# GpSimd's state drives in one instruction each, and one more of them per sequence

## The chip, the cores and the metric

The kernel runs on one core of a Trainium2 chip. The metric is the device time of one execution in microseconds (us), as the median of several runs.

## The reference, cut to what matters

A float32 input of four sequences of 512 positions and 128 channels passes through four residual stages: an attention of RWKV kind, a gated feed-forward block, a Mamba block, and the same feed-forward block again. The change lies in the Mamba block's recurrence. It has 256 inner channels and 16 states for each:

```python
def step(h, inp):
    u_t, dt_t, b_t, c_t = inp
    h = jnp.exp(dt_t[..., None] * A) * h + (dt_t * u_t)[..., None] * b_t[:, None, :]
    y = jnp.einsum('bds,bs->bd', h, c_t)
    return (h, y)
```

`b_t` and `c_t` have one number for each state and position, shared by all channels; `dt_t` and `u_t` have one for each channel and position.

## The kernel before, in words

Channels lie on the 128 partitions, in `DH = 2` halves h of 512 positions each, so that one tile of a sequence is 128x1024. Each engine has an instruction list of its own, in an order written out by hand, with semaphores between them; an instruction whose wait isn't met holds everything behind it on its engine.

After the three other stages (up to about 150 us) comes the state loop over 64 units n = 16 g + s: sequence g of 4, state s of 16. Sequences 1, 2 and 3 are units 16 to 31, 32 to 47 and 48 to 63. A unit has these steps:

- decay (ScalarE, line 884, two instructions): exp(dt times A) for the state, into one of two pairs of PSUM banks. It waits for the scan two units before.
- drive: dt times u (`DU`, 128x1024) times the state's row of b. Three of four units, n % 4 < 3, are driven by VectorE (line 1205): the row is first spread over the partitions by a matmul of TensorE ("spread", lines 532 and 537) into one PSUM bank, so that a spread waits for VectorE's drive before. Units with n % 4 == 3 (`APART`) are driven by GpSimd (line 1424), in two halves h, from a row that a DMA of the sync queue has spread into SBUF (`b_ring`, two rows).
- scan (VectorE, line 1217): the recurrence along the positions, into `state_ring[n % 4]`. It needs the drive, the decay and the weigh of unit n - 4.
- weigh (GpSimd, line 1409; VectorE does unit 63): the state times the row of c, which a DMA loads four units ahead (`c_ring`).
- sum ("total", TensorE, line 563, four matmul records): adds the weighed state into the sequence's output bank.

VectorE's order in iteration n: drive n (if it is its own), scan n - 1, then the extra work of that state: in s = 2 the gate of the sequence before (line 1226), in s = 8 the statistics of its last normalisation (lines 994, 998), in s = 9, 10, 11 of sequences 2 and 3 a hidden part of the last feed-forward block (line 1170).

TensorE's order in iteration n: the next spread (if unit n is driven by VectorE), sum n - 3, then that feed-forward block's matmuls of a sequence before: gate products (line 503) in s = 14, 15 and 0 of the next, up products (line 508) in s = 8, 9, 10, the down product (lines 514, 517) in s = 11. Its queue is in order: a sum whose weigh isn't done holds the spread behind it.

GpSimd's order in iteration n, before:

```python
if n < NS * B - 1:
    weigh(n)
if n % RING == APART and n + 1 < NS * B:
    drive_apart(n // RING + 1, 0)
if n % RING == 0 and n >= 1:
    drive_apart(n // RING, 1)
if g < B - 1 and s in (NS - 7, NS - 6):
    drive_input(g + 1, s - NS + 7)
if g >= 1 and s == RING * 2:
    last_root(g - 1)
```

`drive_input` (line 1398) makes a half of the next sequence's `DU` in s = 9 and s = 10. `last_root` is four small instructions on the statistics of VectorE (lines 1333, 1339, 1389, 1392), called the root group below.

The functions that the change touches, with what calls them:

Of the kernel before, what the change touches and what calls it, by code (L numbers as in the profile page):

```python
# [22 lines left out]
ALU = mybir.AluOpType  # L23
# [14 lines left out]
RANK, NS, TAPS = 8, 16, 4  # L38
RING = 4
APART = RING - 1  # L40
LAG = 3
TERMS = 6
SMALL = 5
# [8 lines left out]
SKIP = CONVB + DH  # L52
ALOG = SKIP + DH
NVEC = ALOG + DH * NS


def last_ffn(q, j, m=0):
# [19 lines left out]
def build(nc, x_in, vec_in, att_in, fkw_in, frw_in, fvw_in, ffn_in, inp_in, xpj_in, dtw_in, outp_in,  # L77
          ident_in, sel_in, out):
    with ExitStack() as ctx:
# [3 lines left out]
        def sem(name):  # L83
            return ctx.enter_context(nc.semaphore(name))
# [78 lines left out]
        term_ring = [SCR[:, 2 * (3 * RING + r):2 * (3 * RING + r) + 2, :] for r in range(RING)]  # L163
        term_ring += [XI[q][:, :, 0:T] for q in range(B - 2, B)]
        c_ring = [PP[r][:, 0:T] for r in range(RING)]
        b_ring = [XI[0][:, h, 0:T] for h in range(DH)]
        bank_y, bank_b, bank_f = PS[0], PA[1], PB[1]
        bank_o = [bank_f] * (B - 1)
        last_o, last_turned, last_downs = [PA[3], PB[3]], [PA[0], PB[0]], [PA[3], PB[3]]
# [52 lines left out]
            sem(n) for n in ("zeros_set", "b_spread", "decayed", "driven", "driven_apart", "scanned", "weighed",  # L222
                             "y_summed"))
        bc_stored = [sem(f"bc_stored{q}") for q in QS]
        c_loaded, b_loaded = [sem(f"c_loaded{r}") for r in range(RING)], [sem(f"b_loaded{r}") for r in range(2)]
        y_gated, o_out = sem("y_gated"), sem("o_out")

        x_view = x_in.rearrange("(q n p) c -> q p n c", q=B, p=P)
# [21 lines left out]
        @block.sync  # L250
        def _(sp):
            sp.dma_start(blocks(X[0][:, :]), x_view[0]).then_inc(x_loaded[0], 16)
            sp.dma_start(blocks(X[1][:, :]), x_view[1]).then_inc(x_loaded[1], 16)
            sp.dma_start(eye[:], ident_in).then_inc(loaded_m, 16)
            sp.dma_start(att[:], att_in).then_inc(loaded_a, 16)
            sp.dma_start(fkw[:], fkw_in).then_inc(loaded_f, 16)
            sp.dma_start(frw[:], frw_in).then_inc(loaded_f, 16)
            sp.dma_start(fvw[:], fvw_in).then_inc(loaded_f, 16)
            sp.dma_start(inp[:], inp_in).then_inc(loaded_s, 16)
            sp.dma_start(xpj[:], xpj_in).then_inc(loaded_s, 16)  # L260
            sp.dma_start(dtw[:], dtw_in).then_inc(loaded_s, 16)
            sp.dma_start(outp[:], outp_in).then_inc(loaded_s, 16)
            sp.dma_start(sel[:], sel_in[:, 0:NS, :]).then_inc(loaded_s, 16)
            for q in QS:
                sp.wait_ge(rows_taken, q + 1)
                sp.dma_start(bc_rows[q], U[q][32:32 + 2 * NS, :]).then_inc(bc_stored[q], 16)

            def store(q):
                sp.wait_ge(x_last, q + 1)
                sp.dma_start(out_view[q], blocks(X[q][:, :])).then_inc(out_stored, 16)  # L270

            def load_b(i):

                g, s = divmod(RING * i + APART, NS)
                if s == APART:
                    sp.wait_ge(bc_stored[g], 16)
                if i >= 2:
                    sp.wait_ge(driven_apart, i - 1)
                sp.dma_start(b_ring[i % 2], bc_rows[g][s:s + 1, :].to_broadcast([P, T])).then_inc(b_loaded[i % 2], 16)

            sp.wait_ge(conv_done, 1)
            load_b(0)
            for n in range(NS * B):
                g, s = divmod(n, NS)
                if n >= RING:
                    sp.wait_ge(weighed, n - RING + 1)
                sp.dma_start(c_ring[n % RING], bc_rows[g][NS + s:NS + s + 1, :].to_broadcast([P, T])).then_inc(c_loaded[n % RING], 16)
                if n % RING == 0 and n + RING < NS * B:
                    load_b(n // RING + 1)
                if n == NS * (B - 1):  # L290
                    store(0)
            for q in QS[1:B - 1]:
                store(q)
            for m in range(2):
                sp.wait_ge(x_last, B + m)
                sp.dma_start(half_view[m], blocks(half(X[B - 1], m))).then_inc(out_stored, 16)
            sp.wait_ge(out_stored, 16 * (B + 1))
# [3 lines left out]
        def _(pe):  # L301
# [219 lines left out]

            def drive_number(n):

                return APART * (n // RING) + n % RING

            def spread(n):

# [41 lines left out]
            spread(0)  # L569
            for n in range(NS * B):  # L570
                g, s = divmod(n, NS)
                ahead = n + 2 if n % RING == APART - 1 else n + 1
                if n % RING < APART and ahead < NS * B:
                    spread(ahead)
                if s == LAG:
                    begin_total(g)
                if n >= LAG:
                    total(n - LAG)
                for q in QS[1:]:
                    step = s - SPLIT_FROM - 2 * (q - 1)  # L580
                    if g == 0 and step == 1:
                        first_rest(q)
                    if g == 0 and step == 2:
                        second_rest(q)
                if g >= 2 and s == 0:
                    gate(g - 2, HJ - 1)
                if g == 1 and s == LAG + 1:
                    pe.wait_ge(stack3, B - 1)
                if g >= 1 and s in (LAG + 1, LAG + 3):
                    if g >= 2:  # L590
                        pe.wait_ge(gate_kept, HJ * (g - 1))
                    for k in range(2):
                        mamba_output(g - 1, s - LAG - 1 + k)
                if g >= 2 and 2 * RING <= s < 2 * RING + HJ:
                    pe.wait_ge(x_mamba, g)
                    up(g - 2, s - 2 * RING)
                if g >= 2 and s == 2 * RING + HJ:
                    down(g - 2)
                if g >= 1 and s == NS - 3:
                    if g >= 2:  # L600
                        pe.wait_ge(x_last, g - 1)
                    pe.wait_ge(x_mamba, g)
                    turn(5, g - 1)
                if g >= 1 and s >= NS - 2:
                    gate(g - 1, s - NS + 2)
# [40 lines left out]
            total(NS * B - 1)  # L646
            last_output(0)
            last_output(1)
            pe.wait_ge(driven, APART * NS * B // RING)
            for j in range(HJ):  # L650
                up(B - 2, j)
            last_turn(0)
# [318 lines left out]
        def _(dve):  # L971
# [226 lines left out]
                step(unit)  # L1198

            def drive(n):  # L1200
                d, r = APART * (n // RING) + n % RING, n % RING
                dve.wait_ge(b_spread, d + 1)
                if n >= RING:
                    dve.wait_ge(scanned, n - RING + 1)
                ve.tensor_tensor(drive_ring[r], DU[n // NS][:], bank_b.unsqueeze(1).to_broadcast([P, DH, T]),  # L1205
                                 ALU.mult).then_inc(driven, 1)

            def scan(n):
                i, r = divmod(n, RING)
                if r == APART:  # L1210
                    dve.wait_ge(driven_apart, i + 1)
                else:
                    dve.wait_ge(driven, APART * i + r + 1)
                dve.wait_ge(decayed, n + 1)
                if n >= RING:
                    dve.wait_ge(weighed, n - RING + 1)
                ve.tensor_tensor_scan(flat(state_ring[r]), flat(decay_ring[r % 2]), flat(drive_ring[r]), 0.0,  # L1217
                                      ALU.mult, ALU.add).then_inc(scanned, 1)
# [22 lines left out]
            for n in range(NS * B):  # L1241
                g, s = divmod(n, NS)
                if g >= 1 and s == 0:
                    dve.wait_ge(du_made, g)
                if n % RING != APART and n > 2:
                    drive(n)
                if n >= 1:
                    scan(n - 1)
# [76 lines left out]
        def _(pool):  # L1325
# [83 lines left out]
                gp.tensor_tensor(term_ring[n % TERMS], state_ring[r], c_ring[r].unsqueeze(1).to_broadcast([P, DH, T]),  # L1409
                                 ALU.mult).then_inc(weighed, 1)  # L1410

            def drive_apart(i, h):

                g = RING * i // NS
                if h == 0:
                    pool.wait_ge(b_loaded[i % 2], 16 * (i // 2 + 1))
                    if RING * i % NS == 0:
                        if g == 0:
                            pool.wait_ge(du_first, 1)
                        else:  # L1420
                            pool.wait_ge(du_made, g)
                if i >= 1 and h == 0:
                    pool.wait_ge(scanned, RING * i)
                made = gp.tensor_tensor(drive_ring[APART][:, h, :], DU[g][:, h, :], b_ring[i % 2], ALU.mult)  # L1424
                if h == DH - 1:
                    made.then_inc(driven_apart, 1)

            pool.wait_ge(xc_made, B)
            drive_apart(0, 0)
            drive_apart(0, 1)  # L1430
            for n in range(NS * B):
                g, s = divmod(n, NS)
                if n < NS * B - 1:
                    weigh(n)
                if n % RING == APART and n + 1 < NS * B:
                    drive_apart(n // RING + 1, 0)
                if n % RING == 0 and n >= 1:
                    drive_apart(n // RING, 1)
                if g < B - 1 and s in (NS - 7, NS - 6):
                    drive_input(g + 1, s - NS + 7)  # L1440
                if g >= 1 and s == RING * 2:
                    last_root(g - 1)
            for m in range(2):
                n = slice(m * (NB // 2), (m + 1) * (NB // 2))
# [59 lines left out]
```

## Time and profile before

| | us |
|---|---|
| median of 3 runs | 395.15 (394.89 to 396.56) |
| the profiled execution's own time | 395.38 |
| its span, first to last instruction | 393.6 |
| the state loop, first scan to end of last | 156.8 to 369.0 |

The span is what the trace covers; the execution's own time has 1.8 us around it. A row of a timeline has start and duration in us, engine, line, operation, output<-inputs, shapes, count, and in brackets the engine's idle time before it with what ended it. A row of stretches has start:end, length, and then for PE (matmul), PEld (weight load), DVE (VectorE), ACT (ScalarE) and POOL (GpSimd) busy us with the instructions counted in brackets; TensorE's granted clock as a share of full speed; the DMA engines' busy share; GB/s. A row of groups has busy us and mean ns of one, and the idle time before. A row of waits has who waited, for whom: us in all, times, longest.

### The profile page before, as it was taken

To read this page: it belongs to the slowest core of one execution; us is meant where nothing else is said; L and a number is where in the kernel's file an instruction comes from. 1 tells how busy PE (TensorE), PEld (TensorE's weight loads), DVE (VectorE), ACT (ScalarE), POOL (GpSimd) and SP (SyncE) were. 2 spreads that over 40 slices of the span, in tenths; PEclk is the share of its full clock that TensorE was granted. 3 is DMA by queue.
4 is the path that set the end of the run, shared out by engine and by line. 5 is a ranking of instruction groups with operands and counts; after the bars stand their busy time and mean duration, and the time that the engine had idled before them with its cause. 6 is when DMAs were issued, how large, how long until landed. Compare 5 with 4: busy or idle time off the path is not lost.

```text
span 393.6 us, 3989 instructions
## 1 busy us (share of the span) xinstructions
PE 341.5 (87%) x1220; PEld 177.0 (45%) x1220; DVE 330.0 (84%) x501; ACT 224.9 (57%) x352; POOL 251.6 (64%) x181
## 2 busy tenths in 40 slices
PE   0799999999999997599987886588979978889997
PEld 0343667777667432133322432233525324336366
DVE  6797897584567973959999999989999999999672
ACT  2599888853323988427543453658534666544511
POOL 4543562341224002549999998999999999988510
PEclk9999999999999998579999999999999999999999
DMA  8300000000000005213224432233332344313001
GB/s 258 113 0 1 2 0 2 2 2 0 0 2 1 0 13 163 89 57 91 96 80 124 114 110 91 70 107 110 114 98 82 108 116 120 111 54 108 0 0 55
DMA packets 17575, 26.19 MB, mean 67 GB/s; under 512 B 1801, under 2 KB 6418, under 8 KB 17554
## 3 DMA queue, kind: packets, MB, share of 16 engines
q1 hardware_dynamic: 16210, 24.79, 20.4%
q10 hardware_dynamic: 1344, 1.14, 1.0%
q8 instruction: 10, 0.16, 0.2%
q14 instruction: 11, 0.09, 0.1%
HBM read 24.61 MB, written 1.31 MB: 66 GB/s over the span
## 4 chain that ended last, share of the span: by engine, by line
PE 46%; DVE 21%; POOL 12%; issue 10%; ACT 9%; DMA 1%; POOLq 0%; DVEq 0%; ACTq 0%
DVE SCR L1217 13%; PE PS L315 8%; PE PS L322 7%; POOL SCR L1409 5%; ACT PS L884 5%; DVE SCR L1205 4%; PE PS L563 3%; PE PS L408 3%; POOL XI L1409 3%; PE PS L413 3%; POOL SCR L1424 3%; PE PS L517 2%; PE PS L369 2%; PE PS L370 2%; PE PS L309 2%
## 5 line engine op out<-in xcount | busy, mean ns | idle before, releaser
L1217 DVE TENSOR_TENSOR_SCAN SCR<-PS,SCR 128x1024 f32<-128x1024 f32 x64 | 144.9, 2278 | 3.5 <-ACT PS L884 2.4
L884 ACT ACTIVATE PS<-DT,nega 128x511 f32<-128x511 f32 x128 | 82.9, 680 | 77.0 <-DVE SCR L1217 76.7
L1409 POOL TENSOR_TENSOR SCR<-SCR,PP 128x1024 f32<-128x1024 f32 x43 | 101.4, 2368 | 10.9 <-DVE SCR L1217 10.9
L563 PE MATMUL PS<-SCR,eye 128*128 128x512 f32 x176 | 85.1, 607 | 5.3 <-POOL SCR L1409 5.2
L1205 DVE TENSOR_TENSOR SCR<-DU,PS 128x1024 f32<-128x1024 f32 x48 | 57.5, 1198 | 7.2 <-PE PS L532 5.6
L1424 POOL TENSOR_TENSOR SCR<-DU,XI 128x512 f32<-128x512 f32 x32 | 40.9, 1280 | 26.9 <-DMA XI<-bc_rows 26.9
L563 PEld LDWEIGHTS PS<-SCR,eye 128*128 128x128 f32 x176 | 32.7, 193 | 41.4 <-issue 29.9
L1409 POOL TENSOR_TENSOR XI<-SCR,PP 128x1024 f32<-128x1024 f32 x20 | 47.4, 2376 | 5.6 <-DVE SCR L1217 5.6
L563 PE MATMUL PS<-XI,eye 128*128 128x512 f32 x80 | 38.0, 598 | 1.2 <-POOL XI L1409 1.2
L1333 POOL TENSOR_SCALAR rstd<-moments 128x4 f32<-128x4 f32 x19 | 4.5, 237 | 44.0 <-DVE moments L998 43.2
L537 PE MATMUL PS<-H,sel 128*128 128x512 bf16 x36 | 13.9, 385 | 15.2 <-DVE SCR L1205 14.9
L1339 POOL TENSOR_TENSOR rstd<-rstd,power 128x4 f32<-128x4 f32 (+1 forms) x19 | 24.9, 1310 | 1.6
L532 PE MATMUL PS<-U,eye 16*128 16x512 f32 x24 | 16.2, 759 | 6.7 <-DVE SCR L1205 6.7
L563 PEld LDWEIGHTS PS<-XI,eye 128*128 128x128 f32 x80 | 14.8, 191 | 15.7 <-issue 12.4
L537 PEld LDWEIGHTS PS<-H,sel 128*128 128x128 bf16 x36 | 3.5, 96 | 35.3 <-DVE SCR L1205 34.8
L309 PE MATMUL PS<-eye,SCR 128*128 128x128 f32 x64 | 9.9, 282 | 9.4 <-DVE SCR L1010 9.4
L1010 DVE TENSOR_SCALAR SCR<-X,moments,rstd 128x128 f32<-128x128 f32 x48 | 15.6, 387 | 2.5 <-POOL rstd L1339 2.5
L1155 DVE SCALAR_TENSOR_TENSOR XC<-XI,vec,XC 128x512 f32<-128x512 f32 x24 | 16.7, 748 | 0.3
L994 DVE BATCH_NORM_STATS2 stats<-X 128x6 f32<-128x128 f32 x60 | 12.9, 276 | 3.2 <-DMA X<-in_x_dram 3.0
L322 PEld LDWEIGHTS PS<-fvw,SCR 128*128 128x128 f32 x128 | 14.8, 192 | 1.0 <-issue 1.0
L322 PE MATMUL PS<-fvw,SCR 128*128 128x128 f32 x128 | 14.9, 275 | 0.0
L315 PE MATMUL PS<-H,att 128*128 128x512 f32 x24 | 13.4, 640 | 1.6 <-ACT H L708 1.6
(182 smaller groups left out, 606.7 us busy)
## 6 DMA issues: line engine op xcount, KB each, us to landing
PP<-bc_rows SPq DMA_DIRECT2D x64, 256.0 KB, 3.1
XI<-bc_rows SPq DMA_DIRECT2D x16, 256.0 KB, 3.3
out_dram<-X SPq DMA_DIRECT2D x3, 256.0 KB, 3.6
ffn_int<-in_ffn_dram ACTq DMA_DIRECT2D x1, 576.0 KB, 8.4
X<-in_x_dram SPq DMA_DIRECT2D x2, 256.0 KB, 3.8
X<-in_x_dram ACTq DMA_DIRECT2D x2, 256.0 KB, 6.1
sel<-in_sel_dram SPq DMA_DIRECT2D x1, 512.0 KB
att<-in_att_dram SPq DMA_DIRECT2D x1, 256.0 KB, 6.5
```

Source lines behind the costliest of these rows:

```text
L309: last = nc.tensor.transpose(blocks(first_bank[k == 5][q])[:, n, :], blocks(src)[:, n, :], ident)
L315: last = mm(dst, w, src, start=(start and j == 0), stop=(j == len(terms) - 1), skip_group_check=True)
L322: last = mm(blocks(dst)[:, n, :], blocks(src)[:, n, :], w, start=(j == 0), stop=(j == len(srcs) - 1), skip_group_check=True)
L537: mm(bank_b, sel[:, s, :], ST[g], start=True, stop=True).then_inc(b_spread, 1)
L563: last = mm(bank_y[:, h, :], ident, term_ring[n % TERMS][:, h, :], start=False, stop=(n % NS == NS - 1), skip_group_check=True)
L884: last = activation(decay_ring[n % 2][:, h, 1:T], DT[g][:, h, 1:T], ACT.Exp, scale=nega[:, NS * h + s:NS * h + s + 1])
L1155: last = ve.scalar_tensor_tensor(out=XC[q][:, h, :], in0=XI[q][:, h, tap:tap + T], scalar=v(CONVW + TAPS * h + tap), in1=XC[q][:, h, :], o ...
L1205: ve.tensor_tensor(drive_ring[r], DU[n // NS][:], bank_b.unsqueeze(1).to_broadcast([P, DH, T]), ALU.mult).then_inc(driven, 1)
L1217: ve.tensor_tensor_scan(flat(state_ring[r]), flat(decay_ring[r % 2]), flat(drive_ring[r]), 0.0, ALU.mult, ALU.add).then_inc(scanned, 1)
L1339: gp.tensor_tensor(rstd[q][:, 0:m, :], rstd[q][:, 0:m, :], power[:, 0:m, :], ALU.pow).then_inc(rstd_made[k], 1)
L1409: gp.tensor_tensor(term_ring[n % TERMS], state_ring[r], c_ring[r].unsqueeze(1).to_broadcast([P, DH, T]), ALU.mult).then_inc(weighed, 1)
L1424: made = gp.tensor_tensor(drive_ring[APART][:, h, :], DU[g][:, h, :], b_ring[i % 2], ALU.mult)
```

## The change

GpSimd makes each of its drives in one instruction over both halves, right behind the weigh of the unit four before. State 9 of sequences 1 to 3 (units 25, 41 and 57) becomes a fifth drive of GpSimd; VectorE and the spreads leave it out, so VectorE makes 45 drives and GpSimd 19. The b rows get a ring of four, in what were the two halves of `XI[0]` and `XI[1]`, so the first load waits for two convolutions instead of one; the rows are issued seven units ahead of their unit. `last_root` is called in s = 7 instead of s = 8.

```diff
+EXTRA = 9
+ROWS = 4
+def is_apart(n):
+
+    return n % RING == APART or (n >= NS and n % NS == EXTRA)
+
+
+APART_UNITS = [n for n in range(NS * B) if is_apart(n)]
+VECTOR_UNITS = [n for n in range(NS * B) if not is_apart(n)]
...
-        b_ring = [XI[0][:, h, 0:T] for h in range(DH)]
+        b_ring = [XI[i // DH][:, i % DH, 0:T] for i in range(ROWS)]
...
-                if i >= 2:
-                    sp.wait_ge(driven_apart, i - 1)
-                sp.dma_start(b_ring[i % 2], bc_rows[g][s:s + 1, :].to_broadcast([P, T])).then_inc(b_loaded[i % 2], 16)
-
-            sp.wait_ge(conv_done, 1)
+                if i >= ROWS:
+                    sp.wait_ge(driven_apart, i - ROWS + 1)
+                sp.dma_start(b_ring[i % ROWS], bc_rows[g][s:s + 1, :].to_broadcast([P, T])).then_inc(b_loaded[i % ROWS], 16)
+
+            sp.wait_ge(conv_done, 2)
...
-                if n % RING == 0 and n + RING < NS * B:
-                    load_b(n // RING + 1)
+                if n + RING + APART in APART_UNITS:
+                    load_b(APART_UNITS.index(n + RING + APART))
...
-                ahead = n + 2 if n % RING == APART - 1 else n + 1
-                if n % RING < APART and ahead < NS * B:
-                    spread(ahead)
+                if not is_apart(n) and n != VECTOR_UNITS[-1]:
+                    spread(VECTOR_UNITS[VECTOR_UNITS.index(n) + 1])
...
-                if n % RING != APART and n > 2:
+                if not is_apart(n) and n > 2:
                     drive(n)
...
+            def drive_apart(n):
+
+                i, g = APART_UNITS.index(n), n // NS
+                pool.wait_ge(b_loaded[i % ROWS], 16 * (i // ROWS + 1))
+                if n % NS == APART:
+                    if g == 0:
+                        pool.wait_ge(du_first, 1)
+                    else:
+                        pool.wait_ge(du_made, g)
+                if n >= RING:
+                    pool.wait_ge(scanned, n - RING + 1)
+                gp.tensor_tensor(drive_ring[n % RING], DU[g][:], b_ring[i % ROWS].unsqueeze(1).to_broadcast([P, DH, T]),
+                                 ALU.mult).then_inc(driven_apart, 1)
...
-                if n % RING == APART and n + 1 < NS * B:
-                    drive_apart(n // RING + 1, 0)
-                if n % RING == 0 and n >= 1:
-                    drive_apart(n // RING, 1)
+                if n + RING in APART_UNITS:
+                    drive_apart(n + RING)
                 if g < B - 1 and s in (NS - 7, NS - 6):
                     drive_input(g + 1, s - NS + 7)
-                if g >= 1 and s == RING * 2:
+                if g >= 1 and s == RING * 2 - 1:
                     last_root(g - 1)
```

## Rows read from the trace of the kernel before

**Rows 1.** The page: span, and the issues of the C rows.

```profile
span 393.6 us, 3989 instructions
...
PP<-bc_rows SPq DMA_DIRECT2D x64, 256.0 KB, 3.1
```

**Rows 2.** Stretches of sequences 1, 2 and 3, in this order.

```profile
211.80:263.80 52.00, 39.05 (x112) 16.94 (x112) 50.96 (x39) 26.32 (x45) 50.34 (x31) 1.00 0.32 99
263.80:317.50 53.70, 47.27 (x157) 22.89 (x155) 52.69 (x41) 31.09 (x50) 52.59 (x32) 1.00 0.35 107
317.50:369.00 51.50, 44.28 (x149) 21.82 (x149) 50.60 (x39) 29.06 (x46) 47.98 (x28) 1.00 0.29 88
```

**Rows 3.** Groups of instructions, shapes kept apart.

```profile
L1205 DVE TENSOR_TENSOR SCR<-DU,PS 128x1024 f32<-128x1024 f32 x48 | 57.5, 1198 | 7.2 <-PE PS L532 5.6 <-PE PS L537 1.6
...
L1424 POOL TENSOR_TENSOR SCR<-DU,XI 128x512 f32<-128x512 f32 x32 | 40.9, 1280 | 26.9 <-DMA XI<-bc_rows 26.9
...
L1398 POOL TENSOR_TENSOR DU<-DT,XC 128x512 f32<-128x512 f32 x6 | 7.6, 1271 | 0.0
...
L1373 POOL TENSOR_TENSOR SCR<-H 128x512 f32<-128x512 f32 x4 | 4.1, 1037 | 12.2 <-ACT H L756 12.2
```

**Rows 4.** The weighs of line 1409: ns min/median/max, first and last start.

```profile
L1409 POOL TENSOR_TENSOR SCR<-SCR,PP x43: 2335/2360/2456, 159.2 to 367.2; 128x1024 f32<-128x1024 f32 x43
```

**Rows 5.** Waits from 211 to 370 us.

```profile
POOL SCR L1409 <- DVE SCR L1217: 3.9, 6, 0.9
...
DVE SCR L1205 <- PE PS L537: 1.6, 2, 0.8
```

**Rows 6.** GpSimd's timeline in sequence 1: weighs 19, 20, 24, 25, 28 and drives.

```profile
224.21 2.37 POOL L1409 TENSOR_TENSOR SCR<-SCR,PP 128x1024 f32<-128x1024 f32 x1 [0.18 <-DVE SCR L1217]
226.53 1.27 POOL L1424 TENSOR_TENSOR SCR<-DU,XI 128x512 f32<-128x512 f32 x1
227.76 2.35 POOL L1409 TENSOR_TENSOR SCR<-SCR,PP 128x1024 f32<-128x1024 f32 x1
...
240.81 2.36 POOL L1409 TENSOR_TENSOR SCR<-SCR,PP 128x1024 f32<-128x1024 f32 x1 [0.91 <-DVE SCR L1217]
243.12 1.27 POOL L1424 TENSOR_TENSOR SCR<-DU,XI 128x512 f32<-128x512 f32 x1
...
246.20 2.36 POOL L1409 TENSOR_TENSOR SCR<-SCR,PP 128x1024 f32<-128x1024 f32 x1
...
256.82 2.37 POOL L1409 TENSOR_TENSOR XI<-SCR,PP 128x1024 f32<-128x1024 f32 x1
```

**Rows 7.** VectorE's timeline: scans 31, 32, 35, 51 and drives 33, 45, 61.

```profile
260.45 2.29 DVE L1217 TENSOR_TENSOR_SCAN SCR<-PS,SCR 128x1024 f32<-128x1024 f32 x1 [1.00 <-POOL SCR L1424]
262.66 1.19 DVE L1205 TENSOR_TENSOR SCR<-DU,PS 128x1024 f32<-128x1024 f32 x1
263.77 2.28 DVE L1217 TENSOR_TENSOR_SCAN SCR<-PS,SCR 128x1024 f32<-128x1024 f32 x1
...
273.97 2.28 DVE L1217 TENSOR_TENSOR_SCAN SCR<-PS,SCR 128x1024 f32<-128x1024 f32 x1
...
304.27 1.22 DVE L1205 TENSOR_TENSOR SCR<-DU,PS 128x1024 f32<-128x1024 f32 x1 [0.82 <-PE PS L537]
...
327.57 2.28 DVE L1217 TENSOR_TENSOR_SCAN SCR<-PS,SCR 128x1024 f32<-128x1024 f32 x1
...
357.87 1.22 DVE L1205 TENSOR_TENSOR SCR<-DU,PS 128x1024 f32<-128x1024 f32 x1 [0.82 <-PE PS L537]
```

**Rows 8.** TensorE's timeline: sum 28 and spread 33, sum 40 and spread 45.

```profile
259.24 1.99 PE L563 MATMUL PS<-XI,eye 128*128 128x512 f32 x4 [0.71 <-POOL XI L1409]
...
261.92 0.38 PE L537 MATMUL PS<-H,sel 128*128 128x512 bf16 x1
...
298.42 1.88 PE L563 MATMUL PS<-XI,eye 128*128 128x512 f32 x4
...
303.85 0.38 PE L537 MATMUL PS<-H,sel 128*128 128x512 bf16 x1
```

More of the change, by code:

```diff
@@ L224, in build @@
         bc_stored = [sem(f"bc_stored{q}") for q in QS]
-        c_loaded, b_loaded = [sem(f"c_loaded{r}") for r in range(RING)], [sem(f"b_loaded{r}") for r in range(2)]
+        c_loaded, b_loaded = [sem(f"c_loaded{r}") for r in range(RING)], [sem(f"b_loaded{r}") for r in range(ROWS)]
         y_gated, o_out = sem("y_gated"), sem("o_out")
@@ L272, in load_b @@
             def load_b(i):
-                g, s = divmod(RING * i + APART, NS)
+                g, s = divmod(APART_UNITS[i], NS)
                 if s == APART:
                     sp.wait_ge(bc_stored[g], 16)
-                if i >= 2:
-                    sp.wait_ge(driven_apart, i - 1)
-                sp.dma_start(b_ring[i % 2], bc_rows[g][s:s + 1, :].to_broadcast([P, T])).then_inc(b_loaded[i % 2], 16)
-            sp.wait_ge(conv_done, 1)
+                if i >= ROWS:
+                    sp.wait_ge(driven_apart, i - ROWS + 1)
+                sp.dma_start(b_ring[i % ROWS], bc_rows[g][s:s + 1, :].to_broadcast([P, T])).then_inc(b_loaded[i % ROWS], 16)
+            sp.wait_ge(conv_done, 2)
             load_b(0)
@@ L522, in drive_number @@
             def drive_number(n):
-                return APART * (n // RING) + n % RING
+                return VECTOR_UNITS.index(n)
             def spread(n):
@@ L648, in _ @@
             last_output(1)
-            pe.wait_ge(driven, APART * NS * B // RING)
+            pe.wait_ge(driven, len(VECTOR_UNITS))
             for j in range(HJ):
@@ L1200, in drive @@
             def drive(n):
-                d, r = APART * (n // RING) + n % RING, n % RING
+                d, r = VECTOR_UNITS.index(n), n % RING
                 dve.wait_ge(b_spread, d + 1)
@@ L1208, in scan @@
             def scan(n):
-                i, r = divmod(n, RING)
-                if r == APART:
-                    dve.wait_ge(driven_apart, i + 1)
+                r = n % RING
+                if is_apart(n):
+                    dve.wait_ge(driven_apart, APART_UNITS.index(n) + 1)
                 else:
-                    dve.wait_ge(driven, APART * i + r + 1)
+                    dve.wait_ge(driven, VECTOR_UNITS.index(n) + 1)
                 dve.wait_ge(decayed, n + 1)
@@ L1410, in weigh @@
                                  ALU.mult).then_inc(weighed, 1)
[L1412 to L1426, printed above, removed]
+            def drive_apart(n):
[10 more added lines that the diff above has]
+                                 ALU.mult).then_inc(driven_apart, 1)
             pool.wait_ge(xc_made, B)
-            drive_apart(0, 0)
-            drive_apart(0, 1)
+            drive_apart(APART)
             for n in range(NS * B):
```

## The prediction, made before the changed kernel was run

> **What bounds the kernel now.** I began with the page for the span [rows 1], took the stretches of the state loop one sequence at a time [rows 2], then the groups of instructions with their durations [rows 3, 4], then the list of waits in the loop [rows 5], and last the timelines of GpSimd, VectorE and TensorE [rows 6 to 8]. In the loop VectorE is busy 50.96 of 52.00, 52.69 of 53.70 and 50.60 of 51.50 us in sequences 1, 2 and 3 (the reader is to compare DVE and POOL with the length of each stretch) [rows 2]. So VectorE sets the pace, but GpSimd stands right behind it: 50.34, 52.59 and 47.98 us. A share over the whole span would hide this. VectorE's waits on others inside the loop are small: 1.0 us for GpSimd's drive of unit 31 [rows 7] and twice 0.8 us for a spread of TensorE [rows 5]. GpSimd waits 3.9 us in 6 places for a scan, in the weighs that write SCR [rows 5], so it has a little room, in some places more than in others.
>
> **Prices, as steps from start to start.** Neighbours overlap by some 0.05 us, so I use steps. VectorE: drive 1.11 (262.66 to 263.77), scan 2.20 (260.45 to 262.66, less 0.01) [rows 7]. GpSimd: weigh 2.32 (224.21 to 226.53), half a drive 1.23 (226.53 to 227.76), the root group 1.85 (the half drive of 243.12 plus 1.23 is 244.35, the next weigh starts at 246.20) [rows 6]; half a drive input is of a half drive's shape and mean (1271 against 1280 ns) [rows 3], so 1.23.
>
> The whole drive is not in the trace: 128x1024, two SBUF operands, the second one spread over h. The weigh has exactly this form, so I take its 2.32. Bounds: two halves unfused, 2.46 [rows 6]; the cheapest two-operand half of GpSimd, 1037 ns [rows 3], twice, less the overlap: 2.03.
>
> The Trainium skill (GPSIMD Engine Reference, section 3.1) prices this arithmetic at about 2.6 cycles of 1.2 GHz per element, 1.11 us for 512 more elements; on top of the 1.28 us of a half this gives, as an estimate, 2.39 where the weigh's row has 2.36, and ten drives at 0.03 more would put the sum 0.3 us higher.
>
> **The change, part by part.**
> 1. Halves to whole: each of the 16 old drives costs GpSimd 2.32 in place of 2.46, 0.14 less. But it also moves the second half: before, half h=1 stood behind the weigh of the next unit; now both stand ahead of it. So that weigh starts up to 1.09 later (2.32 less 1.23), and the drive itself is ready some 2.5 us sooner, which removes the 1.00 us that VectorE waited before the scan of unit 31 [rows 7].
> 2. State 9 in sequences 1 to 3: VectorE loses three drives, 3 x 1.11 = 3.3 us. GpSimd gains three, 3 x 2.32 = 7.0 us, each behind the weigh of state 5. TensorE loses three spreads (0.38 each), which VectorE did not wait for beyond the two places of [rows 5].
> 3. The root group of the sequence before is moved from behind the weigh of state 8 to ahead of it (and behind the drive of state 11): 1.85 us.
> 4. The ring of four rows and the wait for a second convolution: 19 loads instead of 16, of the same 256 KB as the C rows, which land 3.1 us after issue [rows 1]; they are issued from the sync queue seven units ahead in place of being waited for by GpSimd; the queue behind them holds the C loads, which have a ring distance of four weighs, 4 x 2.32 less one weigh, 7.0 us, for that landing of 3.1. The convolutions lie before the last rows are taken, so the second wait has long been met. Cost nothing; if that cover went, 0.3 us of issue per load would lie before a C load and still inside 7.0.
> 5. Sequence 0 has no state 9 and no root group: VectorE's waits there are on TensorE. I take nothing from it.
>
> **Work per sequence.** GpSimd, sequences 1 and 2: 16 weighs 37.1, five drives 11.6, two halves of the next input 2.5, root 1.85: 53.1 us, where it was 37.1 + 9.8 + 2.5 + 1.85 = 51.3. VectorE falls from 52.7 to 51.6 in sequence 2. So GpSimd becomes the longer one. The Trainium skill (GPSIMD Engine Reference, section 4.1) says to keep two-input elementwise work on VectorE since GpSimd takes about twice as long; the rows agree (2360 against 1198 ns) [rows 3, 4], and this change trades 1.1 us there for 2.3 us here.
>
> **Where it bites.** A sum over the sequence isn't enough, since GpSimd catches up in its easy parts. The place is the weigh of state 8. From the weigh of state 3 (which starts right on its scan) GpSimd has in a row: weighs 3, 4, 5, 6, 7, drives 7, 9, 11, root: eight products and the root before the weigh of state 8 starts, 8 x 2.32 + 1.87 (root with its 0.02 of gaps) = 20.4 us. I checked that none of the weighs 4 to 7 finds its scan unfinished.
> Sequence 1: 224.21 + 20.4 = 244.6 for the weigh of unit 24, before at 240.81 behind an idle 0.91. Its end, 247.0, is followed by its sum on TensorE and spread 29 behind that: VectorE's drive 29 goes at 249.3, where it would have been ready at 248.35 (1.11 ahead of its old 249.45). That eats the 1.1 us of drive 25. Then weighs 24 to 27 (9.3), two input halves (2.5) and the whole drive 31 (2.3) put weigh 28 at 258.7 to 261.1, before 256.82 to 259.19 [rows 6]. TensorE's queue is in order: sum 28 starts 0.05 after that weigh, and from its start to spread 33 are 2.68 us (259.24 to 261.92), the spread takes 0.38 [rows 8]; drive 33 waits for it: 261.07 + 0.05 + 2.68 + 0.38 + 0.04 = 264.2, before 262.66 [rows 7]. Slip +1.56. VectorE, free at 261.4 (249.3 and three drives and four scans, 12.1), stands 2.8 us. From there on everything is late by that, and GpSimd catches up by unit 35.
> Sequence 2: scan 35 ended at 276.25 [rows 7], now 277.8. Weigh 35 starts 0.08 later, and the weigh of unit 40 at 277.9 + 20.4 = 298.3, ends at 300.7. Its sum stands ahead of the down product and spread 45 on TensorE: 298.42 to 303.85 in the rows, 5.43, and with the cold start of the sum (0.07), the spread and the gaps 5.97 [rows 8]. Drive 45 starts at 306.7, before 304.27 [rows 7]: slip +2.40, 0.84 more. Before, that sum waited for the up product, since weigh 40 had ended three us earlier.
> Sequence 3: the same chain, scan 51 ends at 329.85 + 2.40 = 332.25; weigh 51, 20.4, the weigh's 2.36, 5.97: drive 61 at 361.1, before 357.87: slip +3.2. No more work of GpSimd is late after this, and the tail shifts as it is.
>
> **Sum.** 1.56 + 0.84 + 0.84 = +3.2 us. The profiled execution took 395.38, 0.23 above the median of the three (395.15), with 1.8 outside its span. 395.38 + 3.2 = 398.6 by it, 398.4 on the median; I say 398.5. With the bounds for the whole drive, ten of them on this path (four, three, three): at 2.46, +1.4, so 400.0; at 2.03, -2.9, so 395.7.
>
> **Rivals.**
> A. VectorE stays the bound and the change gains: three drives, 3.3, and the 1.00 of unit 31: -4.3, so 391. For it: VectorE has the greater busy time in each sequence [rows 2], and by sums GpSimd is over it by 1.5 us only, in two sequences. Against it: the queue order above. It decides at the eight products and the root: in sequences 2 and 3 the old distance from scan 35 to drive 45 is 28.02 (276.25 to 304.27); the new chain takes 28.84. It is even if the three drives step at 2.04, and the full gain needs all eight products at 2.08. Chance 0.15.
> B. No change within 2 us, about 395: GpSimd steps a little faster than the neighbours I read (2.22 for all would make sequences 2 and 3 even, and the first slip 0.3), or TensorE's queue has the slack to take the sum later. For it: three slips of 0.8 to 1.6 are each a few per cent of 54. Against: the steps are read off plain rows. Chance 0.13.
> C. Slower by over 5 us, 401 and more: weighs and drives lengthen with more of them back to back. The longest weighs, 2456 ns, show that some are [rows 4]; at 2456 against the median of 2360 ns, 0.1 more a step, the 31 products of the three chains (13, 9, 9) add 3 us to the 3.2: 401.5. Against: the median holds for most. Chance 0.10.
> The forecast has 0.62, with its own range 395.7 to 400.3; about 0.08 of that lies under 397.1. A measurement of this kernel can tell 0.5%, 2 us, from no change. So slower 0.54 + 0.10 = 0.64, same 0.13 + 0.08 = 0.21, faster 0.15. The range for 8 in 10 leaves out the gain and the far end of C: 394.5 to 401.
>
> **What the profile after would show.** GpSimd's drives: 19 of 128x1024 at about 2.36 us. VectorE's drives: 45, and its idle time before them in the loop for the bf16 spread up from 1.6 us in 2 places [rows 5] to some 9 in 4 (drives 29, 33, 45, 61), ending on TensorE; no wait for a drive of GpSimd. GpSimd's busy time at 53 us in sequences 1 and 2, without a gap from the weigh of state 3 to that of state 15. The weigh of state 8 directly behind a root group. I am wrong if that weigh finds its scan unfinished, if VectorE's idle time for the spreads stays under 3 us, or if whole drives take well under 2.3.

## The result and the profile after

The changed kernel takes 399.39 us as the median of 7 runs (398.05 to 399.7), the kernel before 395.18 (394.2 to 396.63, 7 runs). The ratio is 1.0091, with a 95% interval of 1.0074 to 1.0109: slower by about 3.6 us. The forecast was 398.5 in a range of 394.5 to 401.0.

The page of the changed kernel: its span, VectorE's drives (now line 1215) and GpSimd's drives (line 1433).

```profile
span 397.1 us, 3962 instructions
...
L1215 DVE TENSOR_TENSOR SCR<-DU,PS 128x1024 f32<-128x1024 f32 x45 | 54.0, 1199 | 14.4 <-PE PS L548 6.1
L1433 POOL TENSOR_TENSOR SCR<-DU,XI 128x1024 f32<-128x1024 f32 x19 | 44.8, 2358 | 27.1 <-DMA XI<-bc_rows 27.1
```

VectorE is rid of 3.5 us of drives and waits 7.2 us more before those left [rows 3]. A whole drive has 2358 ns, the weigh's price.

Its stretches of sequences 1, 2 and 3, cut at the first scan of each:

```profile
212.60:266.10 53.50, 39.53 (x109) 17.74 (x112) 49.99 (x38) 26.07 (x45) 52.58 (x28) 0.97 0.31 103
266.10:320.40 54.30, 46.47 (x153) 22.57 (x153) 51.63 (x41) 31.41 (x50) 53.59 (x29) 1.00 0.33 109
320.40:372.50 52.10, 44.25 (x147) 21.85 (x148) 49.39 (x38) 28.91 (x46) 49.59 (x25) 1.00 0.29 92
```

Against [rows 2] they are longer by 1.5, 0.6 and 0.6 us, while VectorE's busy time in each fell by 1.0 to 1.2. GpSimd now has the greater busy time in all three. The 3.5 us between the two spans are 0.74 before the first scan (157.58 against 156.84) and 2.8 in the loop. The 0.74 is there at 15 us already, in the loads and the first statistics, which the change doesn't touch. The kernel of the first experiment below, which is the same up to there, has its first scan at 156.85, so it is a difference of executions.

GpSimd's timeline from the weigh of unit 35 to that of unit 40, state 3 to state 8 of sequence 2:

```profile
278.48 2.36 POOL L1419 TENSOR_TENSOR XI<-SCR,PP 128x1024 f32<-128x1024 f32 x1 [0.46 <-DVE SCR L1227]
280.80 2.35 POOL L1433 TENSOR_TENSOR SCR<-DU,XI 128x1024 f32<-128x1024 f32 x1
283.10 4.67 POOL L1419 TENSOR_TENSOR SCR<-SCR,PP 128x1024 f32<-128x1024 f32 x2
287.72 2.36 POOL L1433 TENSOR_TENSOR SCR<-DU,XI 128x1024 f32<-128x1024 f32 x1
290.03 4.66 POOL L1419 TENSOR_TENSOR SCR<-SCR,PP 128x1024 f32<-128x1024 f32 x2
294.65 2.36 POOL L1433 TENSOR_TENSOR SCR<-DU,XI 128x1024 f32<-128x1024 f32 x1
297.09 0.19 POOL L1343 TENSOR_SCALAR rstd<-moments 128x4 f32<-128x4 f32 x1
297.36 1.04 POOL L1349 TENSOR_TENSOR rstd<-rstd,power 128x4 f32<-128x4 f32 x1
...
298.85 4.69 POOL L1419 TENSOR_TENSOR XI<-SCR,PP 128x1024 f32<-128x1024 f32 x2
```

This is the chain of eight products and the root group. It takes 298.85 - 278.48 = 20.37 us here, 20.37 in sequence 1 (225.04 to 245.41) and 20.42 in sequence 3 (332.75 to 353.17); 20.4 was forecast. The weigh of state 8 of this sequence starts 5.0 us after its scan has ended, in the kernel before 0.08.

Then TensorE's timeline: the sum of unit 24 and spread 29, the sum of unit 56 and spread 61.

```profile
247.81 3.60 PE L574 MATMUL PS<-SCR,eye 128*128 128x512 f32 x4 [4.11 <-POOL SCR L1419]
251.25 0.38 PE L548 MATMUL PS<-H,sel 128*128 128x512 bf16 x1
...
355.58 1.98 PE L574 MATMUL PS<-SCR,eye 128*128 128x512 f32 x4 [1.71 <-POOL SCR L1419]
...
360.97 0.38 PE L548 MATMUL PS<-H,sel 128*128 128x512 bf16 x1
```

And VectorE's: drives 29, 33, 45 and 61, each held by a spread. (The record of spread 45 is missing from the trace, which is why the third names no engine.)

```profile
251.67 1.22 DVE L1215 TENSOR_TENSOR SCR<-DU,PS 128x1024 f32<-128x1024 f32 x1 [2.44 <-PE PS L548]
...
264.93 1.22 DVE L1215 TENSOR_TENSOR SCR<-DU,PS 128x1024 f32<-128x1024 f32 x1 [1.04 <-PE PS L548]
...
307.09 1.22 DVE L1215 TENSOR_TENSOR SCR<-DU,PS 128x1024 f32<-128x1024 f32 x1 [2.63 <-remote]
...
361.39 1.22 DVE L1215 TENSOR_TENSOR SCR<-DU,PS 128x1024 f32<-128x1024 f32 x1 [2.65 <-PE PS L548]
```

These four waits, 8.8 us, stand where there were 1.6 in two places (drives 45 and 61) and 1.0 before scan 31 [rows 5, 7]. The sum of unit 24 shows something else: four matmuls in 3.60 us, where the others take 1.98. TensorE had stood still for 4.11 us before it, and the granted clock in that stretch is 0.66 of full speed, a mean of the levels 1.2 and 2.4 GHz:

```profile
247.00:252.00 5.00, 4.19 (x7) 1.80 (x8) 2.56 (x3) 2.66 (x5) 5.00 (x4) 0.66 0.38 135
```

### The profile page after: what moved, and what is told of

It is laid out like the page before. It is cut to its first block, busy times and chain, and to the rows that moved or that the text cites. A ratio compares the mean times of both kernels' runs of the same rounds, so it can differ in the third digit from the quotient of the medians.

```text
span 397.1 us, 3962 instructions
## 1 busy us (share of the span) xinstructions
PE 341.1 (86%) x1209; PEld 177.4 (45%) x1217; DVE 326.8 (82%) x498; ACT 224.8 (57%) x352; POOL 255.8 (64%) x168
## 4 chain that ended last, share of the span: by engine, by line
PE 46%; DVE 20%; issue 11%; POOL 11%; ACT 8%; DMA 2%; another core or an unknown queue 1%; POOLq 0%; DVEq 0%; SPq 0%; ACTq 0%
DVE SCR L1227 13%; PE PS L326 8%; PE PS L333 7%; ACT PS L894 5%; PE PS L574 4%; DVE SCR L1215 4%; POOL SCR L1419 4%; POOL SCR L1433 3%; POOL XI L1419 3%; PE PS L419 3%; PE PS L424 3%; PE PS L380 2%; PE PS L381 2%; PE PS L543 2%; PE PS L320 2%
## 5 line engine op out<-in xcount | busy, mean ns | idle before, releaser
L1419 POOL TENSOR_TENSOR SCR<-SCR,PP 128x1024 f32<-128x1024 f32 x43 | 100.7, 2358 | 10.0 <-DVE SCR L1227 9.9
L574 PE MATMUL PS<-SCR,eye 128*128 128x512 f32 x176 | 87.0, 619 | 13.6 <-POOL SCR L1419 11.9
L1215 DVE TENSOR_TENSOR SCR<-DU,PS 128x1024 f32<-128x1024 f32 x45 | 54.0, 1199 | 14.4 <-PE PS L548 6.1
L1433 POOL TENSOR_TENSOR SCR<-DU,XI 128x1024 f32<-128x1024 f32 x19 | 44.8, 2358 | 27.1 <-DMA XI<-bc_rows 27.1
L548 PE MATMUL PS<-H,sel 128*128 128x512 bf16 x26 | 10.0, 384 | 6.7 <-DVE SCR L1215 6.5
L806 ACT ACTIVATE SCR<-PS 128x512 f32<-128x512 f32 x12 | 7.2, 597 | 12.6 <-PE PS L419 12.6
```

What stands on the lines that cost most here:

```text
L574: last = mm(bank_y[:, h, :], ident, term_ring[n % TERMS][:, h, :], start=False, stop=(n % NS == NS - 1), skip_group_check=True)
L1433: gp.tensor_tensor(drive_ring[n % RING], DU[g][:], b_ring[i % ROWS].unsqueeze(1).to_broadcast([P, DH, T]), ALU.mult).then_inc(driven_apart, 1)
```

## The experiments

Theory 1 is the prediction's: GpSimd's queue ahead of the weigh of state 8, passed on by TensorE's queue in order. Theory 2 and the other rivals stand with each run. All ratios are to the kernel before, on the same chip, with a 95% interval.

**The root group back behind the weigh of state 8.**

```diff
-                if g >= 1 and s == RING * 2 - 1:
+                if g >= 1 and s == RING * 2:
                     last_root(g - 1)
```

> The changed kernel with the root group put back behind the weigh of state 8. Theory 1 (GpSimd's queue ahead of the weigh of state 8, held through TensorE's queue): the weighs of units 40 and 56 start about 1.9 us sooner and VectorE's waits before drives 45 and 61 (2.6 us each) shrink to about 0.8, so sequences 2 and 3 gain the 1.1 us of their missing drive instead of losing 0.7: about -3.6 us against the changed kernel; sequence 1 is not helped, because the root group still lies ahead of the weigh of unit 28, on which spread 33 waits (+1.4 there). In all about 395.5, no change from the kernel before. Theory 2 (the cost is GpSimd's total work, 53.1 us per sequence, wherever its parts stand): the order makes no difference, 399.

Measured: 395.92 us, ratio 1.0008 (0.9997 to 1.0019). Moving 1.85 us of GpSimd's work by one place gives back all that the change cost; the total work is the same, so theory 2 falls. One detail was off. VectorE's timeline of this kernel, drives 29, 33, 45, 49, 61:

```profile
252.72 1.22 DVE L1215 TENSOR_TENSOR SCR<-DU,PS 128x1024 f32<-128x1024 f32 x1 [0.90 <-PE PS L548]
264.22 1.22 DVE L1215 TENSOR_TENSOR SCR<-DU,PS 128x1024 f32<-128x1024 f32 x1 [2.58 <-PE PS L548]
304.57 1.22 DVE L1215 TENSOR_TENSOR SCR<-DU,PS 128x1024 f32<-128x1024 f32 x1 [0.82 <-PE PS L548]
317.72 1.22 DVE L1215 TENSOR_TENSOR SCR<-DU,PS 128x1024 f32<-128x1024 f32 x1 [0.92 <-PE PS L548]
358.08 1.22 DVE L1215 TENSOR_TENSOR SCR<-DU,PS 128x1024 f32<-128x1024 f32 x1 [0.82 <-PE PS L548]
```

Drives 45 and 61 are back at 0.82, as forecast. But drive 49 now waits 0.92: the weigh of state 12 bites in sequence 2 as it does in sequence 1, which I had not worked out once that of state 8 was repaired. So against the kernel before sequence 2 gains 0.2 us, where 1.1 was expected, and sequence 3 its 1.1.

**Whole drives alone.** As above, and with no state 9:

```diff
-    return n % RING == APART or (n >= NS and n % NS == EXTRA)
+    return n % RING == APART
```

> Whole drives alone: no state 9 on GpSimd, root group behind the weigh of state 8; the rows' ring of four stays. Theory 1: the chains to the weighs of states 8 and 12 are no longer than before; the 1.0 us wait for the drive of unit 31 is gone, of which TensorE's chain lets through about 0.4: 394.8, between 394 and 395.5. Theory 2 (the fused drive itself is the harm, as it pushes the weigh behind it back by 1.1 us): about 1 us per sequence slower than before, 398.

Measured: 394.8 us, ratio 0.9994 (0.998 to 1.0007). The fused drive does no harm; its gain is under what can be told. Drive 33 starts 0.3 earlier against the start of its sequence, as the 0.4 of the forecast.

**Halves in the place of the whole drive.**

```diff
-                gp.tensor_tensor(drive_ring[n % RING], DU[g][:], b_ring[i % ROWS].unsqueeze(1).to_broadcast([P, DH, T]),
-                                 ALU.mult).then_inc(driven_apart, 1)
+                for h in range(DH):
+                    made = gp.tensor_tensor(drive_ring[n % RING][:, h, :], DU[g][:, h, :], b_ring[i % ROWS], ALU.mult)
+                made.then_inc(driven_apart, 1)
```

> The changed kernel with each GpSimd drive again in two halves, both at the place of the whole one. Theory 1: 0.14 us more for each of the ten drives that lie on the chains (four in sequence 1, three in 2 and 3), so +1.4 us on the changed kernel: 400.8. If the drives did not lie on the path that sets the end: 399.4, unchanged.

Measured: 402.61 us, ratio 1.0188 (1.0164 to 1.0211), 3.8 us over the changed kernel by the ratios, where 1.4 was expected. The chain from the weigh of unit 35 to that of unit 40 grew from 20.37 to 20.81 us, three times 0.15 as forecast. The rest lies behind it: from the start of that weigh to drive 45 are 9.73 us instead of 8.24. The sum of unit 40 tells why:

```profile
303.21 3.46 PE L574 MATMUL PS<-XI,eye 128*128 128x512 f32 x4 [2.13 <-POOL XI L1419]
```

It took 3.46 us, in the changed kernel 1.98, and the granted clock from 303 to 307 us is 0.60. TensorE had waited 2.13 us for the weigh there, in the changed kernel 1.69. So the halves' own price is as forecast, and the clock's comes on top, which the forecast had no term for.

**One more power ahead of the weigh of state 8.**

```diff
                 gp.tensor_tensor(shift[q][:], shift[q][:], rstd[q][:, 0, :], ALU.mult).then_inc(last_shift, 1)
+                gp.tensor_tensor(spare[:, q, :], rstd[q][:, 0, :], power[:, 0, :], ALU.pow)
```

> The changed kernel with one more small power of GpSimd at the end of each root group (128x4, about 1.04 us, result unused), ahead of the weigh of state 8. Theory 1: the full price lands three times, +3.1 us on the changed kernel: 402.5. Theory 2 (VectorE or TensorE's clock sets the pace and GpSimd has slack): less than 1 us in all.

Measured: 405.06 us, ratio 1.0239 (1.0202 to 1.0277), 5.8 us over the changed kernel by the ratios. Each 1.0 us added there costs all of its 1.0 (the chain is 21.36 us in sequence 2) and more. TensorE's timeline and the stretch in sequence 3 of this kernel, with the granted clock third from the end:

```profile
359.13 3.78 PE L575 MATMUL PS<-SCR,eye 128*128 128x512 f32 x4 [2.69 <-POOL SCR L1421]
...
367.07 0.38 PE L549 MATMUL PS<-H,sel 128*128 128x512 bf16 x1
```

```profile
358.00:363.00 5.00, 3.87 (x6) 1.81 (x7) 3.30 (x2) 0.73 (x2) 5.00 (x3) 0.50 0.24 76
```

From the sum's start to the spread's are 7.94 us, in the changed kernel 5.39. The wait of TensorE before the sum was 1.71 there, with the clock full after it; here it is 2.69, and the clock is at 1.2 GHz. The down product behind that sum (line 529) starts at the low level too. So the late weigh cost once as a wait here and once more as slow matmuls on the same chain.

**All sums one unit later on TensorE.** In the changed kernel, and in the kernel before:

```diff
+SUMS = 4
-                if s == LAG:
+                if s == SUMS:
                     begin_total(g)
-                if n >= LAG:
-                    total(n - LAG)
+                if n >= SUMS:
+                    total(n - SUMS)
...
-                if g >= 1 and s == LAG - 1:
+                if g >= 1 and s == SUMS - 1:
                     gate_y(g - 1)
```

> The changed kernel with TensorE's sums one unit later in its queue (sum n - 4 in place of n - 3 in iteration n; the gate and the start of a sequence's sums go one unit later with them). GpSimd's and VectorE's own work is the same. Theory 1: a late weigh of state 8 or 12 no longer holds a spread; VectorE's waits for spreads in the loop go from 9 us to under 3, drives 29, 45 and 61 go when VectorE is ready. What is left is GpSimd's total and its last weigh (unit 62), which lies where it lay in the kernel before: about 395.2, so -4 us on the changed kernel. Theory 2 (GpSimd's work alone, not the order on TensorE): 399, the lateness only shows elsewhere.

> The kernel before, with the sums one unit later on TensorE and nothing else. Theory 1: GpSimd isn't late enough there for its sums to hold a spread, so the later sums give only the two waits of 0.8 us before drives 45 and 61: 393.6. If the sums held VectorE in the kernel before too: more than 2 us.

Measured: 398.01 us, ratio 1.0069 (1.0047 to 1.0091), on the changed kernel, where 395.2 was expected; 400.31 us, 1.013 (1.009 to 1.0171), on the kernel before, where 393.6 was expected. So the edit itself costs some 5 us and can't price theory 1; it was a bad instrument. VectorE's timeline of the kernel before with this edit shows one reason, drives 22, 38 and 54:

```profile
228.82 1.22 DVE L1207 TENSOR_TENSOR SCR<-DU,PS 128x1024 f32<-128x1024 f32 x1 [1.55 <-PE PS L538]
...
282.47 1.22 DVE L1207 TENSOR_TENSOR SCR<-DU,PS 128x1024 f32<-128x1024 f32 x1 [1.66 <-PE PS L538]
...
337.72 1.22 DVE L1207 TENSOR_TENSOR SCR<-DU,PS 128x1024 f32<-128x1024 f32 x1 [1.66 <-PE PS L538]
```

The start of a sequence's sums, a sum and an output product now all lie in state 4 ahead of one spread. The other reason stands at the end: the last gate waits 4.37 us for the sums, 2.65 in the kernel before. On the changed kernel the edit did free drives 29 and 33 altogether and drives 45 and 61 down to 0.82, while drives 22 and 54 wait 1.52 and 1.66. With this edit in both, the change no longer costs anything: 398.01 against 400.31.

**Two sums of each sequence later, the rest in place**, on the changed kernel:

```diff
-                if n >= LAG:
+                if n > LAG and s in (0, NS - 4):
+                    total(n - LAG - 1)
+                if n >= LAG and s not in (NS - 5, NS - 1):
                     total(n - LAG)
```

> The changed kernel in which TensorE makes two sums of each sequence one iteration later, behind the next spread: that of state 8 (behind spread 45 and its like) and that of state 12. All other sums keep their place, so the pile of work in states 4 and 5 that cost 1.5 us per sequence with all sums late isn't there. Theory 1: the waits of VectorE before drives 29, 33, 45 and 61 (8.8 us in the profile of the changed kernel) vanish, and GpSimd runs without a gap from the weigh of unit 19 to that of unit 62, which becomes what ends last, about 1 us behind its old place: 396. If those waits came from something else than the two sums: 399.4, with waits of the same size.

Measured: 398.2 us, ratio 1.009 (1.0067 to 1.0113), 396 expected. The changed kernel's ratio is 1.0091, so nothing is gained in all. The loop did much of what theory 1 says: drive 29 doesn't wait, drive 33 waits 0.32, drives 45 and 61 wait 0.82, and one new wait of 1.76 stands before drive 34. The last scan starts 0.85 us later than in the kernel before, of which 0.48 lay ahead of the first one; in the changed kernel it is 3.52, of which 0.74. The end gave most of it back: 28.6 us from the start of the last scan instead of 26.9. VectorE's timeline of this kernel, the last weigh and the first half of the last gate:

```profile
371.03 1.23 DVE L1277 TENSOR_TENSOR SCR<-SCR,PP 128x1024 f32<-128x1024 f32 x1 [1.21 <-POOL SCR L1422]
376.30 1.29 DVE L1283 TENSOR_TENSOR XC<-PS,SZ 128x512 f32<-128x512 f32 x2 [4.05 <-PE PS L574]
```

GpSimd's weigh of unit 62 is the last to come, as expected, and the gate waits 4.05 for the sums, 2.65 in the kernel before, since a deferred sum of the last sequence lies there too.

**GpSimd's drive inputs a sequence early.** With the root group behind the weigh of state 8:

```diff
             drive_apart(APART)
+            drive_input(1, 0)
+            drive_input(1, 1)
...
-                if g < B - 1 and s in (NS - 7, NS - 6):
-                    drive_input(g + 1, s - NS + 7)
-                if g >= 1 and s == RING * 2 - 1:
+                if n == RING - 1:
+                    drive_input(2, 0)
+                    drive_input(2, 1)
+                if g == 0 and s in (NS - 7, NS - 6):
+                    drive_input(3, s - NS + 7)
+                if g >= 1 and s == RING * 2:
                     last_root(g - 1)
```

> The changed kernel with the root group behind the weigh of state 8, and with GpSimd's drive inputs one sequence sooner (that of sequence 1 ahead of the loop, of 2 behind the weigh of unit 3, of 3 in states 9 and 10 of sequence 0), where GpSimd waited for scans. It takes 2.5 us out of GpSimd's queue in sequences 1 and 2. Theory 1: the weigh of unit 28 ends 2.5 us sooner and the weigh of state 12 in sequence 2 no longer holds spread 49, so sequence 1 gains about 1 and sequences 2 and 3 each the 1.05 of their missing drive: about 392.1. If VectorE's 3 x 1.1 us don't matter, since something else has taken over: 395 or more.

Measured: 392.81 us, ratio 0.9946 (0.9927 to 0.9965). The stretches of this kernel:

```profile
212.10:263.10 51.00, 39.79 (x111) 17.80 (x112) 49.88 (x38) 25.93 (x45) 50.06 (x26) 0.97 0.37 109
263.10:315.50 52.40, 46.98 (x155) 22.46 (x153) 51.54 (x40) 31.28 (x50) 51.58 (x27) 1.00 0.37 112
315.50:366.00 50.50, 43.40 (x146) 21.39 (x147) 49.48 (x38) 28.87 (x46) 48.54 (x25) 1.00 0.33 95
```

Each is 1.0 to 1.3 us shorter than in [rows 2], so with 2.5 us off GpSimd's queue in sequences 1 and 2 the change gains. How much of that comes from the missing drives shows against the next run.

The early inputs alone, on the kernel before (the same lines without that of the root group, which stays as it was):

> The kernel before with nothing but GpSimd's drive inputs a sequence early. VectorE is the bound there, so all that can go is its wait of 1.0 us for the drive of unit 31: 394.2. If GpSimd's load held the kernel before more than that: 393 or less.

Measured: 393.74 us, ratio 0.9971 (0.9955 to 0.9988); the wait before scan 31 is gone and nothing else. That is 1.1 us in sequence 1, 0.2 in 2 and 0.0 in 3, where the kernel with the missing drives gains 1.0, 1.3 and 1.1. So two of the three missing drives pay, those of sequences 2 and 3. That of sequence 1 does not, as drive 29 waits 1.08 for spread 29. Ahead of that spread is this sum, in the kernel with the missing drives:

```profile
249.54 3.04 PE L574 MATMUL PS<-SCR,eye 128*128 128x512 f32 x4 [1.96 <-POOL SCR L1419]
```

It took 1.06 us more than the usual 1.98, at a granted clock of 0.67 from 249 to 253 us. Of the 2.3 us by which the loop is shorter than with the early inputs alone, 0.7 goes again behind the last scan (27.6 us from its start to the end, where it is 26.9 in the kernel before). By the ratios the two kernels differ by 1.0 us, and their intervals overlap.

**All repairs with the two sums deferred, with and without state 9 on GpSimd.** Three kernels, their edits joined from those above: early inputs and all sums later; early inputs and two sums deferred; the last one without state 9.

> The kernel with drive inputs early and the root group behind the weigh of state 8, plus the sums one unit later on TensorE. Theory 1: neither GpSimd's lateness nor the down product holds a spread, VectorE runs without waits in the loop and the 0.8 us before drives 45 and 61 go as well: about 390.5. If the sums' place no longer matters once GpSimd is on time: 392, as without it.

> State 9 on GpSimd, whole drives, root group behind the weigh of state 8, drive inputs a sequence early, and the two sums deferred. Theory 1: VectorE has no wait in the loop from unit 16 on; 1.1 us at drive 29 and twice 0.8 before drives 45 and 61 go against the kernel with early inputs alone (392.8): 390.3.

> As the kernel with all repairs, but state 9 stays on VectorE. It tells what the fifth drive is worth once GpSimd has the time for it: VectorE's three drives, 3.3 us, so about 393 to 393.5 here against about 390 there. If GpSimd is again the one that decides: no difference between the two.

Measured: 396.9 us, ratio 1.0043 (1.0025 to 1.0061); 395.26 us, 1.002 (0.999 to 1.0049); 398.04 us, 1.0088 (1.006 to 1.0116). All three miss. The first has the waits of state 4 again (1.48, 1.47 and 1.66 us), and in all three the last gate waits 4.22 to 4.68 for the sums. In the profile of the second the loop is 3.3 us shorter than in the kernel before, but its first scan starts 1.9 us later, where the kernel with early inputs alone, which is the same up to there, has 0.35, and its 12 runs spread from 393.4 to 398.17. The two with deferred sums differ only in state 9, and with it on GpSimd the time is 2.7 us less. By the profiles that is 1.2, 2.3 and 1.1 us in sequences 1, 2 and 3 of their loops. The 2.3 isn't the drive alone: drive 45 waits 2.45 in the one without it and 0.82 in the other. The down product of sequence 2 begins alike in both, first in the kernel without state 9, then in that with it:

```profile
299.21 0.67 PE L525 MATMUL PS<-X,eye 128*128 128x128 f32 x2 [1.59 <-DVE SCR L1183]
...
299.25 0.49 PE L525 MATMUL PS<-X,eye 128*128 128x128 f32 x2 [1.59 <-DVE SCR L1183]
```

TensorE stood for the same 1.59 us, but the granted clock from 299 to 303 us is 0.57 in the first, and full in the second. Why it fell in the one and not in the other is not shown.

## Why the prediction was right, point by point

- Price of the whole drive: 2.32 a step was used, 2.30 is seen (280.80 to 283.10; the weigh before it 2.32), mean 2358 ns. The page of the Trainium skill (GPSIMD Engine Reference, section 3.1), whose figure made 2.39 as an estimate, lies 0.03 over.
- The chain to the weigh of state 8: right to 0.1 us in all three sequences, and the run with one more power shows that a part added to it counts in full, and more where the clock falls.
- The place of the root group: shown by its move alone, 399.39 back to 395.92. With it back in its place the three drives cost nothing and gain nothing. What the early root group would cost without state 9 was not run.
- Slips of drives 33, 45 and 61: forecast 1.56, 0.84, 0.84. Measured from the scans behind them, the 0.83 already there at unit 15 taken off: scan 32 at +2.30, so 1.47; scan 44 at +2.83, 0.53 more than scan 32, scan 60 at +3.53, 0.70 more. That is 2.7 where 3.2 was forecast: right in kind, half a us high. From the end of scan 35 to drive 45 are 28.70 us, where the forecast had 28.84, and 0.16 of the slip went into a wait of the gate in state 2 of sequence 2 that the kernel before has and the changed one hasn't.
- Drive 29 was the step that missed: 1.0 us of wait forecast (249.3 against 248.35), 2.44 measured. TensorE, after standing 4.11 us for the weigh of unit 24, made its sum in 3.60 us, with a granted clock of 0.66 in that stretch. I had priced that sum at its usual 1.98. It did not reach the end, because the weigh of unit 28, GpSimd's own, holds drive 33 anyway: that wait is 1.04 instead of the 2.8 forecast.
- The forecast had no term for the clock at all, and that its sum holds even so is luck. The sums of units 40 and 56, ahead of drives 45 and 61, came after waits of 1.69 and 1.71 us and took their 1.98. In the run with halves the first of them came after 2.13 us and took 3.46, and nothing behind it takes such a delay up.
- The median rose by more than the loop's 2.7: 3.6 by the ratio. One profile of each kernel leaves 0.7 of it ahead of the first scan, in code that is the same; whether the other runs have it too can't be seen from them. So the 0.9 us between 398.5 and 399.39 is not one miss but a loop half a us under the forecast and a start that it didn't cover.
- The rivals. That VectorE stays the bound (391) was wrong for this order of GpSimd's work; once GpSimd has room, two of the three missing drives pay: 392.8. That GpSimd's total alone decides fell with the move of the root group. The longer steps of rival C didn't come: the longest weigh into SCR is 2386 ns, 2456 in the kernel before [rows 4].
- GpSimd's busy time of 53 us in sequences 1 and 2 (52.58 and 53.59), the four places of waiting and no wait for a drive of GpSimd came as listed; the Trainium skill's rule (GPSIMD Engine Reference, section 4.1) to keep two-input work on VectorE held for the kernel as changed (1.0091) and not for the one with early inputs (0.9946), though a drive takes 2358 ns on GpSimd and 1199 on VectorE.

## What to carry to other kernels

Moving work from the bound engine to one with 2 to 7% of room can lose even when both totals look fair: add up what the receiving engine has queued between the last place where it is on time and the first result that someone else waits for, and follow that result through the waiting engine's queue. Small instructions moved ahead of such a result cost at least their full time here, and more where the matmuls behind the wait ran at the lower clock. Before moving more onto an engine, look for its idle time elsewhere (here the start of the loop) and put there what has no deadline.

## What the runs showed that I had not expected

A wait of TensorE can cost twice. After standing 4.11 and 2.69 us for a weigh, its next four matmuls took 3.60 and 3.78 us instead of 1.98, at a granted clock of 0.66 and 0.50 in those stretches; after 1.71 us they took 1.98. Together with the wait this made one more us on GpSimd cost up to 3.5 us in a sequence (scan 60 against scan 44: +4.24 in the run with one more power, +0.70 in the changed kernel).

But the wait alone does not tell whether the clock falls. The same sum of sequence 1, in the kernel with early inputs and in the one with early inputs and two sums deferred, in this order:

```profile
238.45 1.99 PE L574 MATMUL PS<-XI,eye 128*128 128x512 f32 x4 [1.99 <-POOL XI L1419]
...
240.30 3.56 PE L574 MATMUL PS<-XI,eye 128*128 128x512 f32 x4 [1.98 <-POOL XI L1422]
```

TensorE's timeline ahead of this sum, from the output products on, is alike in both. So the clock's part can come or stay away where the kernel has done the same, and with one profile of each kernel how often it comes is open. The spread of the runs fits: the changed kernel's lie within 1.7 us, those with one more power within 4.9.

And shifting TensorE's sums by one unit, which takes no time of its own, made the kernel before 5 us slower.
